# One transformer layer on one core: query-weight norm from a Gram matrix, output norm off the chain, second batch embedded in the setup, next pair projected early

### Which function is being tuned?

```python
v  = W @ u;    v  = v / norm(v)
u2 = W.T @ v;  u2 = u2 / norm(u2)
sig = einsum('c,cd,d->', v, W, u2)
return W / sig * sigma

x = layernorm(h)                       # h: embedded tokens, 128 wide
q, k, v = split(x @ sn(w_qkv).T, 3)    # sn: as above
dots = q @ k.T * exp(temperature)      # the diagonal is masked out
h = h + softmax(dots) @ v @ sn(w_out).T + b_out
```

### What was edited?

1. **Query-weight norm.** W.T a = (W.T W) u. PE forms the Gram matrix W.T W of the row-wise weights (12 products into one bank), ACT copies it out, one product with u gives g = W.T a; |a|^2 is u.g. DVE needs two operations, u x g and g x g.
2. **Output norm.** Its products stand after the embedding and after the first projections; its squares, sum and ratio in steps (0,0) and (0,1) of pair 0. POOL's power is taken in two parts.
3. **Second batch.** All four `embed` calls stand in the setup, `rows_of(1)` behind the tables, and ACT takes all four results there.
4. **Pair 0's work table.** The second head's projections stand at (0,1) to (0,5), the next pair's at (0,6) to (1,1).
5. **Loads.** The embedding table is padded with zeros to 128 rows, the taps are spread to 128 partitions, each has a semaphore. The paired weights are no longer loaded in the setup; the row-wise ones come third on SP, the output weights later; u comes first on ACT.

The diff, cut to its core:

```diff
-        FIRST = {(0, 0): "e2", (0, 1): "e3", (0, 4): "dk0", (0, 5): "dk1", (0, 6): "dq0", (0, 7): "dq1",
-                 (1, 1): "q0", (1, 2): "q1", (1, 3): "k0", (1, 4): "k1"}
+        FIRST = {(0, 1): "dk0", (0, 2): "dk1", (0, 4): "dq0", (0, 5): "dq1", (0, 6): "q0", (0, 7): "q1",
+                 (1, 0): "k0", (1, 1): "k1"}
...
+        EMBED_BANKS = (0, 1, 2, WORK)
...
         @block.sync
-            sp.dma_start(emb_sb[0:VOCAB, :], emb).then_inc(tables_loaded, 16)
+            sp.dma_start(emb_sb[:, :], emb).then_inc(emb_loaded, 16)
...
             tokens(0)
-            sp.dma_start(u_sb[:, :], u_cols).then_inc(wt_loaded, 16)
-            sp.dma_start(wt_sb..., w_pairs[0:H // 2]...).then_inc(wt_loaded, 16)
...
+            sp.dma_start(wr_sb, wqkv_rows).then_inc(rows_loaded, 16)
+            tokens(1)
...
         @block.tensor
-            pe.wait_ge(wt_loaded, 32)
+            pe.wait_ge(rows_loaded, 16)
             for t in range(12):
-                ...
-                pe.matmul(v_ps[:, t:t + 1], rows, u_sb[:, 0:1], start=True, stop=True)
+                last = pe.matmul(gram_ps, wr_sb[:, t, :], wr_sb[:, t, :], start=t == 0, stop=t == 11)
+            last.then_inc(setup_pe, 1)
+            pe.wait_ge(u_loaded, 16)
+            pe.wait_ge(setup_act, 2)
+            pe.matmul(gu_ps, gram_sb, u_sb[:, 0:1], start=True, stop=True).then_inc(setup_pe, 1)
+            pe.wait_ge(setup_dve, SETUP_TABLES)
+            for c in range(4):
+                if c % 2 == 0:
+                    pe.wait_ge(one_hot_ready, c + 2)
+                embed(c).then_inc(h_mm, 1)
...
+            pe.wait_ge(xt_done, 2)
+            for t in range(4):
+                last = pe.matmul(u2_ps[:, t:t + 1], wor_sb[:, t * P:(t + 1) * P], norm_sb[:, 12:13],
+                                 start=True, stop=True)
...
         @block.vector
+            first_low("dk0")
+            dve.wait_ge(setup_pe, 5)
+            ratio(0, sums_ps)
+            first_low("dk1")
+            dve.wait_ge(setup_pool, 1)
+            dve.wait_ge(sig_loaded, 48)
+            link(dve.tensor_tensor(column(29), column(26), sig[:, 0:1], ALU.mult))
+            link(dve.scalar_tensor_tensor(column(31), column(29), column(28), column(29), ALU.mult, ALU.mult))
+            first_low("dq0")
+            first_low("dq1")
+            dve.wait_ge(setup_act, 5)
...
                         if pair.i == 0 and k == 0 and t < 4:
                             first_values(t)
+                            if t < 2:
+                                output_scale(t)
...
-        "emb": a["L0_tok_emb_weight"],
+        "emb": np.concatenate([a["L0_tok_emb_weight"], np.zeros((P - VOCAB, D), np.float32)]),
```

More of the change, by code:

```diff
@@ L558, in _ @@
             pe.matmul(top, ones[0:VOCAB, :], quant[0:VOCAB, 0:VOCAB], start=True, stop=True).then_inc(setup_pe, 1)
-            pe.wait_ge(wt_loaded, 32)
+            pe.wait_ge(rows_loaded, 16)
             for t in range(12):
-                if t == 8:
-                    pe.wait_ge(proj_loaded, 32)
-                rows = wt_sb[:, t % 4, t // 4, :] if t < 8 else wv_sb[:, (t - 8) * P:(t - 7) * P]
-                pe.matmul(v_ps[:, t:t + 1], rows, u_sb[:, 0:1], start=True, stop=True)
-            for j in range(H // 2):
[L568 to L584, removed]
+                last = pe.matmul(gram_ps, wr_sb[:, t, :], wr_sb[:, t, :], start=t == 0, stop=t == 11)
[8 more added lines that the diff above has]
+                embed(c).then_inc(h_mm, 1)
+            pe.wait_ge(wout_loaded, 32)
+            for j in range(H // 2):
+                last = pe.matmul(v_ps, wo_sb[:, j, :], u_sb[:, 1 + j:2 + j], start=j == 0, stop=j == H // 2 - 1)
             last.then_inc(setup_pe, 1)
@@ L607, in _ @@
             pe.wait_ge(twice_loaded, 16)
+            pe.wait_ge(h_ready, 4)
             for kind, bank in FIRST_HEAD.items():
                 pe.wait_ge(xt_done, int(kind[2]) + 1)
+                if kind == "dk1":
+                    pe.wait_ge(setup_act, 4)
                 project_twice(kind, 0, bank).then_inc(first_mm, 1)
                 if kind == "dk0":
[L613 to L615 removed]
+                    pe.wait_ge(setup_dve, SETUP_PRODUCTS)
+                    pe.matmul(sums_ps, ones[:, :], norm_sb[:, 18:20], start=True, stop=True).then_inc(setup_pe, 1)
+            pe.wait_ge(xt_done, 2)
+            for t in range(4):
+                last = pe.matmul(u2_ps[:, t:t + 1], wor_sb[:, t * P:(t + 1) * P], norm_sb[:, 12:13],
+                                 start=True, stop=True)
+            last.then_inc(setup_pe, 1)
             def first_values(t):
                 for i in (2 * t, 2 * t + 1):
+                    if i == 0:
+                        pe.wait_ge(setup_act, 5)
+                    if i == 0:
+                        pe.wait_ge(wv_loaded, 16)
                     if i == 2:
@@ L699, in lagging @@
                     first_values(t)
+                if pair.i == 0 and (k, t) == (0, 0):
+                    pe.wait_ge(setup_dve, SETUP_SQUARES)
+                    pe.matmul(out_sums_ps, ones[:, :], norm_sb[:, 20:22], start=True, stop=True).then_inc(setup_pe, 1)
                 work(pair, k, t)
@@ L724, in work @@
                     return
-                if kind != "e2":
+                if pair.i > 0 or pair.use(k, t) > 1:
                     pe.wait_ge(work_read, pair.use(k, t) - 1)
@@ L883, in _ @@
             act.wait_ge(setup_pe, 2)
-            act.activation(norm_sb[:, 0:13], v_ps, ACT.Copy).then_inc(setup_act, 1)
-            embedded(0)
-            embedded(1)
+            act.activation(gram_sb, gram_ps, ACT.Copy).then_inc(setup_act, 1)
             act.wait_ge(setup_pe, 3)
-            act.activation(norm_sb[:, 13:18], u2_ps, ACT.Copy).then_inc(setup_act, 1)
+            act.activation(norm_sb[:, 0:1], gu_ps, ACT.Copy).then_inc(setup_act, 1)
+            for c in range(4):
+                embedded(c)
+            act.wait_ge(setup_pe, 4)
+            act.activation(norm_sb[:, 12:13], v_ps, ACT.Copy).then_inc(setup_act, 1)
             for c in range(2):
```

119 lines of the change are left out of this document (60 added, 59 removed).

### What does the profiler show before the change?

The page is one execution under the profiler, slowest core; times in us unless marked ns, Lnnn a source line. Parts: engine busy times, 40 slices in busy tenths (PEclk is TensorE's granted clock), DMA queues, the critical chain, the costliest instruction groups (busy, mean ns, idle before and its releaser), DMA issues.

```text
span 534.9 us, 10690 instructions
## 1 busy us (share of the span) xinstructions
PE 502.3 (94%) x3604; PEld 411.5 (77%) x3604; DVE 410.6 (77%) x752; ACT 379.9 (71%) x694; POOL 237.8 (44%) x233
## 2 busy tenths in 40 slices
PE   2999999699999999999999999999999999987678
PEld 2956778588888888888788888888888888855554
DVE  4367998477887787788877887788788999798452
ACT  1147888388788778877888788778777887727565
POOL 1102277456536644663366546734673454612000
PEclk9979999799999999999999999999999999998869
DMA  7500004921772096361540862095239320000002
GB/s 230 225 1 0 2 1 85 225 75 32 157 159 78 10 195 121 80 129 39 119 118 11 178 140 80 21 197 110 78 64 195 78 67 1 2 2 0 1 11 70
DMA packets 30108, 45.25 MB, mean 85 GB/s; under 512 B 3322, under 2 KB 21748, under 8 KB 29812
## 3 DMA queue, kind: packets, MB, share of 16 engines
q1 hardware_dynamic: 29348, 43.69, 35.4%
q10 hardware_dynamic: 720, 1.05, 0.5%
HBM read 6.98 MB, written 1.05 MB: 15 GB/s over the span
## 4 chain that ended last, share of the span: by engine, by line
PE 86%; DVE 4%; ACT 4%; DMA 3%; SPq 1%; POOL 1%; issue 1%; DVEq 0%; POOLq 0%; ACTq 0%
PE ps L677 22%; PE ps L661 20%; PE ps L645 11%; PE ps L646 11%; PE ps L599 4%; PE ps L717 3%; PE ps L594 2%; PE ps L852 2%; ACT v_all L1013 2%; ACT v_all L1035 2%; PE ps L649 2%; DMA arena<-in_w_pairs 1%; PE ps L605 1%; PE ps L863 1%; DMA k_lo<-arena 1%; PE ps L829 1%
## 5 line engine op out<-in xcount | busy, mean ns | idle before, releaser
L418 POOL TENSOR_SCALAR probs<-probs,inv_sum 128x1024 f32<-128x1024 f32 x128 | 144.5, 1129 | 201.8 <-DVE inv_sum L1273 201.8
L1279 DVE TENSOR_REDUCE neg_max<-ps 128x1 f32<-128x1024 f32 x128 | 156.7, 1224 | 72.6 <-PE ps L649 72.4
L970 ACT ACTIVATE pt_hi<-ps 128x512 fp32r<-128x512 f32 x256 | 139.2, 595 | 47.1 <-PE ps L661 46.8
L1267 DVE TENSOR_TENSOR pt_lo<-ps,pt_hi 128x512 fp32r<-128x512 f32 x256 | 162.6, 676 | 1.9 <-ACT pt_hi L970 1.8
L677 PE MATMUL ps<-pt_hi,v_slot 128*128 128x256 f32 x512 | 151.3, 328 | 0.0
L990 ACT ACTIVATE probs<-ps,neg_max 128x1024 f32<-128x1024 f32 x128 | 142.5, 1113 | 0.6 <-ACT x2t L954 0.3
L661 PE MATMUL ps<-ident,probs 128*128 128x128 f32 x1024 | 134.6, 275 | 0.9 <-DVE v_all L1176 0.8
L677 PE MATMUL ps<-pt_lo,v_slot 128*128 128x256 f32 x512 | 128.1, 281 | 0.0
L661 PEld LDWEIGHTS ps<-ident,probs 128*128 128x128 f32 x1024 | 110.6, 141 | 1.5 <-DVE v_all L1176 1.0
L645 PE MATMUL ps<-k_hi,q_st 128*128 128x512 f32 x256 | 103.4, 404 | 5.4 <-DMA k_lo<-arena 4.3
L677 PEld LDWEIGHTS ps<-pt_hi,v_slot 128*128 128x128 f32 x512 | 97.1, 190 | 10.1 <-issue 10.1
(11 more groups left out here) (143 smaller groups left out, 475.9 us busy)
## 6 DMA issues: line engine op xcount, KB each, us to landing
q_st<-arena SPq DMA_DIRECT2D x28, 256.0 KB, 3.7
k_hi<-arena SPq DMA_DIRECT2D x28, 256.0 KB, 5.1
k_lo<-arena SPq DMA_DIRECT2D x28, 256.0 KB, 5.2
v_slot<-v_all SPq DMA_DIRECT2D x14, 512.0 KB, 5.1
arena<-arena SPq DMA_DIRECT2D x28, 256.0 KB, 5.8
f_sb<-in_f SPq DMA_DIRECT2D x2, 1024.0 KB, 11.6
x<-in_tok SPq DMA_DIRECT2D x2, 512.0 KB, 7.8
w_slot<-in_w_pairs SPq DMA_DIRECT2D x8, 128.0 KB, 2.1
```

The lines of the kernel that those rows point to most:

```text
L418: pool.tensor_scalar(probs[:, t % 4, :], probs[:, t % 4, :], inv_sum[:, t % 4:t % 4 + 1], 1.0, ALU.mult, ALU.mult).then_inc(norm_done, 1)
L970: act.activation(dst, ps[:, transposes_bank(t, a, drain), :].rearrange("p (j c) -> p j c", c=P), ACT.Copy).then_inc(hi_done, 1)
L1267: dve.tensor_tensor(pt_lo[at], ps[:, transposes_bank(t, a, drain), :].rearrange("p (j c) -> p j c", c=P), pt_hi[at].bitcast(F32), ALU.subt ...
L1279: dve.tensor_reduce(neg_max[:, t % 4:t % 4 + 1], ps[:, SCORES + 2 * (t % 2):SCORES + 2 * (t % 2) + 2, :].rearrange("p a c -> p (a c)"), AX ...
```

### How long did it take before?

| | |
|---|---|
| median of 3 runs | 534.61 us (532.19 to 534.96) |
| profiled execution | 536.59 us, of it the span of the instructions 534.9 us |
| busy PE / weight load / DVE / ACT / POOL | 502.3 / 411.5 / 410.6 / 379.9 / 237.8 us |
| share of the span | 94% / 77% / 77% / 71% / 44% |
| mean granted clock of PE | 0.967 |

### What did the forecast say?

The prediction took TensorE (PE) to bound the kernel, with 86% of the span. Setup 4.3, first pair 1.8 and boundary 7.25 sum to 13.35 us; from 534.61 that gives 521.3 us, range 516.5 to 527.

### Faster or slower?

The kernel now needs 2.6% less time.

The changed kernel took **519.33 us** (median of 4 runs, 518.91 to 520.0) beside 533.5 us for the kernel before (4 runs, 532.19 to 534.96): a ratio of 0.9735, 95% interval 0.970 to 0.9769. That is 14.2 us less; 13.35 were forecast, and 519.33 lies within 516.5 to 527. The profiled execution took 518.98 us (span 517.3).

A forecast was written before the change was run, and what follows sets the result against it.

The forecast's parts named there:

- The boundary, 7.25: End of the first pair: earlier projections remove PE's wait on loads and the low clock behind it, saving 7.25 us.
- 4 us to spare: End of the first pair: loads done at S + 51.5, next pair's scores due at about S + 55.5.
- Rival 3: End of the first pair: the wait stays because GpSimd's splits queue and the loads land late; 528.5 us, chance 0.07.
- The first pair, 1.8: First pair without the two embeddings: DVE has to carry the first head, 1.8 us gained.
- the 22.65 for the second head's seven steps: Second head of the first pair: seven steps take 22.65 us against 22.9 before, since normalising keeps DVE busy.
- The setup, 4.3: Setup: the first scores, a moment called S, move from 35.94 to 31.6, saving 4.3 us.
- The rows land at 9.1: Setup: the row-wise weights for the Gram matrix land at 9.1 us, bounds 7.6 and 10.6.
- the 1.5 us for the padding: Setup loads: padding to 128 rows lifts the early DMA share of 0.31, landing the rows 1.5 us sooner.
- The clock falls from 24.1: Setup, from the first projection: the clock drops to 0.50 at 24.1 us, as it did before at 25.4.
- rival 1: Setup: the clock stays up through the first projections, first scores 2.1 us earlier than forecast; 519.2 us, chance 0.22.
- Rival 2: Setup stays as long: rows at 10.6, clock up later, embedding takes 10 us, gain 0.5; 525.1 us, chance 0.18.
- Rival 4: First head: PE waits on DVE and the clock drops to 1.2 GHz for the whole head; 543.7 us, chance 0.03.

The follow-up runs named there:

- e1_late: Changed kernel with the next pair's four projections back at steps (1,1) to (1,4); 529.51 us.
- e5_rowsfirst: Changed kernel with the rows' load ahead of the tokens and the first batch's one-hot rows behind the tables; 517.48 us, one run.
- e3_sparse: Changed kernel with twelve added one-column products between the embedding and the output products; 528.34 us.
- e2_rows125: Changed kernel with the tables' two loads on 125 rows again, as before the change; 521.82 us.
- e6_both: Changed kernel with 14 constant products before the Gram product, rows loaded ahead of tokens, and the product of u behind the embedding's first quarter; 517.21 us.
- e9_wide: e6_both plus 128-column instead of one-column output-norm products and four constant products ahead of the first scores; 516.38 us.
- e1_one: Changed kernel with the next pair's four projections at steps (1,0) to (1,3) instead of (0,6) to (1,1); 524.9 us.
- e7_pe: Changed kernel with four extra 128-column products on PE in each of steps 2 to 7 of the first head; 523.88 us, one run.
- e8_dve: Changed kernel with two extra 256-column reductions on DVE in each of steps 1 to 6 of the first head; 528.27 us, one run.

### Why was the prediction right?

- *The boundary, 7.25.* Measured 7.25 in the trace, and 7.2 when the projections alone are put back. The time of the fourth split (S + 40.7 forecast, 40.9 measured) and the removal of the wait held. "4 us to spare" was about right: from SP's first load to PE's restart e1_late takes 92.2 - 81.6 = 10.6, which would put the loads at 82.5 in the changed kernel, some 3 us before the scores (estimated from these two traces). Rival 3 fell.
- *The first pair, 1.8.* Measured 2.6 (1.48 in the first head, 1.11 behind it). The head itself was right: 31.3 - 1.35 = 29.95 forecast, 30.08 measured, though PE is as busy in it as DVE (26.65 and 26.60 of 28). What failed is the 22.65 for the second head's seven steps: they took 21.79, because steps without a projection do fall, to 2.9 and one to 2.38. The embeddings' removal alone gave 2.0.
- *The setup, 4.3.* Measured 5.13 at S, with two terms off in opposite directions.
- **The rows land at 9.1** was wrong: 10.22, and 11.2 to 11.7 in later executions. The step that failed is the 1.5 us for the padding. It read the share of 0.31 from 2 to 4 us as 5 engines of 16, which 128 rows would lift. The first trace of the changed kernel has 0.46 and 128 GB/s there, but the eight later executions with this order of loads have 0.32 to 0.49 and move 78 to 87 GB/s, as the kernel before did with 86: a low share at that time is no sign of the 125 rows. Without the 1.5 the same sum gives 10.6. What holds the rows back is their place: e5_rowsfirst shows that the tokens ahead cost them 2.1.
- **The clock falls from 24.1** was wrong as well: it stayed at 1.00, which was rival 1 (0.22). From the first projection to S it took 5.63, where the forecast had 7.5. Against rival 1 stood that 2.3 us of sparse work were enough before. That was misread. The 2.3 were all one-column products, part of 4.68 us of them, up to the transposes of this row of the kernel before:

```profile
27.88 1.95 PE L589 MATMUL ps<-ident,arena 128*128 128x128 f32 x8
```

In the changed kernel 2.2 us lie between the embedding and the projection at 25.18, but the one-column products are over after 0.82 (22.95 to 23.77), and the transposes of 128 columns follow. e3_sparse shows that more one-column products are enough to lose the clock: with 2.6 us more of them it falls, again inside them (0.73 from 27 to 29; the transposes start at 29.01). Whether the transposes help to keep the clock up or the stretch ahead of them is merely short enough, no run separates.

- *The 125 rows.* By the Trainium skill (DMA: Bandwidth & Descriptors, "Why a DMA increments its semaphore by 16 and not by 1") 128 rows run on 16 engines and 125 on 5. The tables' landing agrees in its direction, 5.87 against 7.95; the number of engines itself no run shows. My step from there to the rows' landing, 1.5 us, did not hold; e2_rows125 shows 0.2 to 0.5.
- *Rival 2* (the setup stays as long) was half right in its first part, the rows at 10.6, and wrong in the other: the Gram product brought the passes to 0.11 for the whole embedding. *Rival 4* needed a low clock in the first head; the clock reads 1.00 there.

The sum came within 2 us of the first measurement because the largest term was exact and because the two errors of the setup cancelled in part, which was luck. The case that happened is rival 1's, with rows later than it had: its time, 519.2, lies nearer to 519.33 than the forecast's 521.3. On the two other chips the ratio was the same within its interval.

### What carries over to other kernels?

Price a wait on the critical engine together with the clock behind it: here 4.7 us of waiting cost 7.2 and 1.8 still cost 3.6, so the last part of a stall is worth as much as the first. When an engine is late in a start-up phase, look first at what stands ahead of its load in the queue and at how dense its own work was before: moving one load, filling PE's idle time with dense products and moving one product gave 4.2 us on top of the change (e6_both), with wider products in the output norm 4.4 (e9_wide). And where a term of a sum rests on the clock, read from the trace before, operation by operation, how much sparse work it had stood and how much it had not, and keep both cases open if the new stretch lies between.

### What did the runs show of the hardware?

- A wait of PE of 1.8 us was enough for a granted clock of 0.50 afterwards (e1_one, 92 to 94), behind a stretch in which PE had been busy without a break. It fell only when PE was at work again: 1.00 from 88 to 90, 0.87 from 90 to 92, with PE back at 90.06. In the wait of 4.7 it fell during the wait (e1_late, 0.54 from 90 to 92).
- PE fully busy with one-column products lost the clock too (e3_sparse, 27 to 31).
- The changed kernel's setup kept its clock around the first scores in six profiled executions (the changed kernel three times, e1_late, e1_one, e7_pe) and lost it in one, e8_dve, which adds nothing before the second maxima: 0.50 from 34 to 36, 1.56 us. What decides it no run shows.
- While the passes take 0.2 instead of 0.11 the records show a granted clock of 1.00 (10.2 to 15 in the changed kernel): the clock column does not tell that state, the duration of a pass does.
